# Four batches of x loaded during the scan, and four half-batch buffers in the output projection

## The diff under test

x of batches 0 to 3 is loaded during the scan, after its last projection has been stored, into `xw`, `nT`, `stage` and `W`. These now live to the end of the kernel, and ScalarE reads x of those batches from there. `attn_out` has four buffers for half batches of `oT`, issues four such loads first, and puts x of batches 4 to 7 between the later ones. The loops of SyncE and TensorE in that stage are unrolled.

```diff
--- before.py
+++ after.py
@@ -27,6 +27,7 @@
 WIN = 64
 MB = 4
 NWIN = T // WIN
+FIRST_X = 4
 
 
 class Chain:
@@ -82,15 +83,15 @@
         }
         m["rings"] = {n: [keep.enter_context(nc.semaphore(f"ex_{n}{s}")) for s in range(8)]
                       for n in ("w_in", "x_in", "added")}
-        with ExitStack() as c:
-            w = projection_buffers(nc, c)
-            front(nc, m, w, x, ln_g, ln_b, w_qkvb, b_qkvb, lanes_dram)
-            scan(nc, m, w, x, lanes_dram, scan_dram)
+        m["x_first"] = [keep.enter_context(nc.semaphore(f"x_first{b}")) for b in range(FIRST_X)]
+        w = projection_buffers(nc, keep)
+        front(nc, m, w, x, ln_g, ln_b, w_qkvb, b_qkvb, lanes_dram)
+        scan(nc, m, w, x, lanes_dram, scan_dram)
         m["x"] = sb("x_again", [P, TILES, D])
         m["bounds"] = sb("bounds", [TILES, 2, E])
         m["CT"] = sb("ct", [TILES, E, P], BF16)
         m["WGU"], m["WD"] = sb("wgu", [P, 8, 2, KC, F]), sb("wd", [FH, 8, 2, D])
-        attn_out(nc, m, x, scan_dram, w_out, b_out)
+        attn_out(nc, m, w, x, scan_dram, w_out, b_out)
         route(nc, m, router_w, w_gate, w_up, w_down, ws_gate_up, ws_down, rows_dram, counts_dram, out)
         rings = m["rings"]
         experts(nc, m, rings, w_gate, w_up, w_down, rows_dram, counts_dram, out)
@@ -113,7 +114,16 @@
 
     return {n: c.enter_context(nc.sbuf_tensor("pj_" + n, shape, F32)) for n, shape in (
         ("W", [P, KC, PROJ]), ("bias", [P, PROJ]), ("gain", [P, KC]), ("off", [P, KC]),
-        ("nT", [P, 2, KC, B, P // 2]), ("xw", [P, B, D]))}
+        ("nT", [P, 2, KC, B, P // 2]), ("xw", [P, B, D]), ("stage", [P, 2, PROJ]))}
+
+
+def first_x(w, b):
+
+    if b == 0:
+        return w["xw"][:]
+    if b == 1:
+        return w["nT"].rearrange("p u k b t -> p (u k b t)").rearrange("p (n d) -> p n d", d=D)
+    return w["stage" if b == 2 else "W"].rearrange("p k f -> p (k f)").rearrange("p (n d) -> p n d", d=D)
 
 
 def by_head(ap, half):
@@ -367,7 +377,7 @@
         oT = sb("oT", [P, P])
         ow = sb("ow", [P, 2, HD, WIN])
         zero = sb("zero", [P, HI * HD])
-        stage = sb("stage", [P, 2, PROJ])
+        stage = w["stage"]
         S = [pb(f"S{h}", [P, 512]) for h in range(2)]
         DU = [pb(f"DU{h}", [P, 512]) for h in range(2)]
         pj = pb("pj", [P, GN])
@@ -480,6 +490,12 @@
                     window(p, s)
             for s in range(2):
                 window(NWIN // 2 - 2, s, x_loads=False)
+            sp.wait_ge(pj_ready, PROJECTED * 8 + 2)
+            sp.wait_ge(tp_ready, PROJECTED * PAIRS_OF_B + 1)
+            for k in range(2):
+                sp.wait_ge(lanes_out[k], PROJECTED * 64 + 1)
+            for b in range(FIRST_X):
+                sp.dma_start(first_x(w, b), x[b].rearrange("(n p) d -> p n d", p=P)).then_inc(m["x_first"][b], 16)
             for s in range(2):
                 window(NWIN // 2 - 1, s, lane_loads=False, project=False, x_loads=False)
             for s in range(2):
@@ -1042,7 +1058,7 @@
             window(NWIN - 1, 1, last=True)
 
 
-def attn_out(nc, m, x, scan_dram, w_out, b_out):
+def attn_out(nc, m, w, x, scan_dram, w_out, b_out):
 
     with ExitStack() as c:
         def sb(name, shape, dt=F32):
@@ -1055,14 +1071,16 @@
             return sems[-1]
 
         W, bias = sb("w_out_sb", [P, KC, D]), sb("bias", [P, D])
-        oT, eps = sb("oT", [P, 2, KC, GN]), sb("eps", [P, 1])
+        NH_O = 2 * B
+        RO = 4
+        oT, eps = sb("oT", [P, RO, KC, GN]), sb("eps", [P, 1])
         ps = [c.enter_context(nc.psum_tensor(f"ao_ps{k}", [P, 512], F32)) for k in range(4)]
         w_in, x_scaled, x_biased, y_ready, bank_free, stat, chain, need_sqrt, have_sqrt, eps_ready = map(sem, (
             "w_in", "x_scaled", "x_biased", "y_ready", "bank_free", "stat", "chain", "need_sqrt", "have_sqrt",
             "eps_ready"))
-        o_in = [sem("o_in0"), sem("o_in1")]
+        o_in = [sem(f"o_in{k}") for k in range(RO)]
         prime(nc, sems)
-        x_in = [c.enter_context(nc.semaphore(f"ao_x_in{b}")) for b in range(B)]
+        x_in = m["x_first"] + [c.enter_context(nc.semaphore(f"ao_x_in{b}")) for b in range(FIRST_X, B)]
         block = c.enter_context(nc.Block())
 
         @block.sync
@@ -1070,38 +1088,36 @@
             sp.dma_start(W[:], w_out.rearrange("(k p) f -> p k f", p=P)).then_inc(w_in, 16)
             sp.dma_start(bias[:], b_out.rearrange("(o f) -> o f", o=1).broadcast_to([P, D])).then_inc(w_in, 16)
 
-            def load(b, s):
-                sp.dma_start(oT[:, s], scan_dram[bass.ds(b, 1), :, s * GN:(s + 1) * GN]
-                             .rearrange("o (c p) t -> p (o c) t", p=P)).then_inc(o_in[s], 16)
+            def load(h):
+
+                b, s = h // 2, h % 2
+                sp.dma_start(oT[:, h % RO], scan_dram[b:b + 1, :, s * GN:(s + 1) * GN]
+                             .rearrange("o (c p) t -> p (o c) t", p=P)).then_inc(o_in[h % RO], 16)
 
             def load_x(b):
                 sp.dma_start(m["x"][:, b * BT:(b + 1) * BT, :], x[b].rearrange("(n p) d -> p n d", p=P)
                              ).then_inc(x_in[b], 16)
 
-            load_x(0)
-            for s in range(2):
-                load(0, s)
-            for b in range(1, B):
-                load_x(b)
-            with sp.Fori(0, B - 1) as b:
-                for s in range(2):
-
-                    sp.wait_ge(y_ready, b * 8 + 4 * (s + 1) + 1)
-                    load(b + 1, s)
+            for h in range(RO):
+                load(h)
+            for h in range(NH_O - RO):
+                if h < B - FIRST_X:
+                    load_x(h + FIRST_X)
+                sp.wait_ge(y_ready, (h + 1) * GT + 1)
+                load(h + RO)
 
         @block.tensor
         def _(pe):
             pe.wait_ge(w_in, 33)
-            with pe.Fori(0, B) as b:
-                for s in range(2):
-                    pe.wait_ge(o_in[s], b * 16 + 16 + 1)
-                    for r in range(GT):
-
-                        pe.wait_ge(bank_free, b * 8 + (4 * s + r + 1) + 1)
-                        for k in range(KC):
-                            last = pe.matmul(ps[r][:, 0:D], oT[:, s, k, r * P:(r + 1) * P], W[:, k, :],
-                                             start=k == 0, stop=k == KC - 1)
-                        last.then_inc(y_ready, 1)
+            for h in range(NH_O):
+                pe.wait_ge(o_in[h % RO], (h // RO + 1) * 16 + 1)
+                for r in range(GT):
+
+                    pe.wait_ge(bank_free, h * GT + r + 2)
+                    for k in range(KC):
+                        last = pe.matmul(ps[r][:, 0:D], oT[:, h % RO, k, r * P:(r + 1) * P], W[:, k, :],
+                                         start=k == 0, stop=k == KC - 1)
+                    last.then_inc(y_ready, 1)
 
         @block.gpsimd
         def _(pool):
@@ -1122,7 +1138,8 @@
                     xt = m["x"][:, bass.ds(n, 1), :].rearrange("p o d -> p (o d)")
 
                     at = r * B + b
-                    act.activation(xt, xt, ACT.Identity, bias=m["shift1"][:, bass.ds(at, 1)],
+                    source = first_x(w, b)[:, r, :] if b < FIRST_X else xt
+                    act.activation(xt, source, ACT.Identity, bias=m["shift1"][:, bass.ds(at, 1)],
                                    scale=m["rs1"][:, bass.ds(at, 1)]).then_inc(x_scaled, 1)
             act.wait_ge(eps_ready, 2)
             act.wait_ge(need_sqrt, 2)
```

## What the kernel has to compute

```python
h = _layernorm(x)                                  # attention's input
normed = _layernorm(h) * ln_g + ln_b
q, k, v, beta = split(normed @ w_qkvb + b_qkvb)    # 16 heads of 16
scan_out = delta_rule_scan(q, k / |k|, v, sigmoid(beta))   # 1024 steps, 8 x 16 lanes
x = x + h + scan_out @ w_out + b_out               # the output projection
x = x + moe(_layernorm(x))                         # routing, 64 experts, top 8, a shared expert
```

## Baseline

| | us |
|---|---|
| time, median of 3 (lowest to highest) | 2265.64 (2264.15 to 2266.48) |
| the profiled execution's own time / its span | 2264.68 / 2263.0 |
| last store of the scan issued | 1523.28 |
| first transfer of the output projection issued (W) | 1529.16 |
| x of batch 0 issued / first two `oT` halves issued | 1530.11 / 1530.58 |
| x of batches 1 to 7 issued | 1531.82 for 20.28 |
| third to fifth `oT` half issued | 1552.47 for 17.39 |
| `oT` issue to landing, min/median/max | 3.7/3.8/10.0 |
| ScalarE, one tile scaled / GpSimd, one tile biased | 0.592 / 0.739 (eight in 4.04 / 5.50) |
| last statistics of the stage begin | 1620.53 (two, 0.74 long) |

### One profiled run, no edit

One profiled execution on the slowest core, in us unless ns is written; L12 is line 12 of the kernel. 1 busy time (PEld: TensorE's weight loads), 2 busy tenths in 40 slices (PEclk: granted clock), 3 DMA queues, 4 the chain that ended last, 5 costly groups with the idle time before them and its releaser, 6 DMA issues. The chain is left out here.

```text
span 2263.0 us, 39645 instructions
## 1 busy us (share of the span) xinstructions
PE 1829.9 (81%) x11264; PEld 1443.1 (64%) x11264; DVE 1697.7 (75%) x4155; ACT 848.0 (37%) x2348; POOL 1320.5 (58%) x1025
## 2 busy tenths in 40 slices
PE   6588988988989989889889887765688886777775
PEld 3476776766867767768677676654555553656664
DVE  6699999899988988989989989973544455555452
ACT  2245444445444544544534433225133331222221
POOL 0587877867868768678777787747000000455554
PEclk9699999999999999999999999996889999898888
DMA  8213112213022122120311220007252123677774
GB/s 235 95 24 94 57 38 85 57 40 94 22 74 75 38 67 79 35 76 22 93 57 38 71 61 10 10 10 230 91 144 84 66 79 86 147 176 173 171 172 77
DMA packets 280790, 189.69 MB, mean 84 GB/s; under 512 B 177696, under 2 KB 272032, under 8 KB 278560
## 3 DMA queue, kind: packets, MB, share of 16 engines
q1 hardware_dynamic: 261040, 161.28, 24.6%
q0 software_dynamic: 12288, 18.88, 4.9%
q10 hardware_dynamic: 7280, 7.34, 1.0%
HBM read 116.92 MB, written 70.55 MB: 83 GB/s over the span
## 5 line engine op out<-in xcount | busy, mean ns | idle before, releaser
L650 PE MATMUL sc_S<-sc_outer,ident 128*128 128x128 f32 x4096 | 596.5, 293 | 204.7 <-DVE sc_outer L1010 166.5
L650 PEld LDWEIGHTS sc_S<-sc_outer,ident 128*128 128x128 f32 x4096 | 513.4, 198 | 352.7 <-issue 181.4
L874 POOL TENSOR_TENSOR sc_sqp<-sc_Sc,sc_lanes 128x1024 f32<-128x1024 f32 x256 | 518.4, 2025 | 137.6 <-ACT sc_Sc L559 135.3
L986 DVE TENSOR_REDUCE sc_DU<-sc_prod 128x32 f32<-128x544 f32 x512 | 370.5, 724 | 41.0 <-DVE sc_prod L974 37.2
L974 DVE TENSOR_TENSOR sc_prod<-sc_S,sc_lanes 128x512 f32<-128x512 f32 x512 | 350.9, 685 | 54.8 <-PE sc_S L650 32.8
L1010 DVE TENSOR_TENSOR sc_outer<-sc_DU,sc_lanes 128x512 f32<-128x512 f32 x512 | 352.9, 689 | 17.1
L559 ACT COPY sc_Sc<-sc_S 128x128 f32<-128x128 f32 x512 | 191.5, 386 | 393.0 <-DVE sc_prod L974 392.6
L856 POOL TENSOR_TENSOR sc_uq<-sc_U,sc_KQ 128x256 f32<-128x256 f32 x256 | 197.0, 769 | 162.4 <-ACT sc_U L508 162.4
L657 PE MATMUL sc_OT<-ident,sc_sqp 128*128 128x128 f32 x2048 | 270.0, 276 | 0.0
L657 PEld LDWEIGHTS sc_OT<-ident,sc_sqp 128*128 128x128 f32 x2048 | 238.1, 144 | 0.0
L704 PE MATMUL sc_pj<-pj_W,pj_nT 128*128 128x512 f32 x448 | 237.1, 612 | 0.7 <-ACT sc_pj L529 0.7
(11 more groups left out here) (187 smaller groups left out, 2834.7 us busy)
## 6 DMA issues: line engine op xcount, KB each, us to landing
sc_lanes<-lanes_dram SPq DMA_DIRECT2D x16, 2048.0 KB, 8.1
lanes_dram<-sc_stage SPq DMA_DIRECT2D x112, 256.0 KB, 4.1
wgu<-in_L_ffn_w_gate_dram SPq DMA_DIRECT2D x64, 192.0 KB, 3.0
wgu<-in_L_ffn_w_up_dram SPq DMA_DIRECT2D x64, 192.0 KB, 3.6
wd<-in_L_ffn_w_down_dram SPq DMA_DIRECT2D x64, 192.0 KB, 3.7
rows_dram<-rt_rows SPq DMA_DIRECT2D x16, 640.0 KB, 3.3
scan_dram<-sc_ow SPq DMA_DIRECT2D x16, 512.0 KB, 4.2
x_again<-in_L_attn_x_dram SPq DMA_DIRECT2D x8, 1024.0 KB, 12.2
```

Source lines behind the costliest of these rows:

```text
L650: last = pe.matmul(S[h][:, 0:HI * HD].rearrange("p (i j) -> p i j", j=HD), m["ident"][:], outer[:, h, :, t, :], start=False, stop=t == MB ...
L874: pool.tensor_tensor(sqp[:, g, :, r].rearrange("p j (t i) -> p j t i", i=HD), Sc[:, b % RS].rearrange("p j (o i) -> p j o i", o=1) .broadc ...
L986: v.tensor_reduce(diff[b % 2][:, h], prod[:, b % 2, half[h]], AX.X, ALU.add, negate=True).then_inc(step[h], 1)
```

## On the chip

Faster: a run takes 1.1% less time than it did.

The changed kernel takes 2241.49 us (median of 4, 2239.26 to 2243.33) where the kernel before took 2264.89 us (2263.36 to 2266.48): ratio 0.9894, 95% interval 0.9872 to 0.9916. Measured once more, on one chip, 2238.96 stands against 2266.77 us: ratio 0.9887 (0.9861 to 0.9914). The first profiled execution took 2242.6 us, its span is 2240.9 us.

What follows compares the result with a forecast made beforehand. The output projection was taken as bound in turn by transfers, TensorE at half clock, then VectorE at 0.86 us a tile. Savings of about 4.5, 13.5, 2.5 and 3.5 us sum to 24 us: 2241.5 us, range 2237 to 2248.

Steps and rivals of the forecast that it cites:

- the four places of the gain: Output projection: earlier first add, no idle behind x, half clock paid once, no waits between batches; sum 24 us.
- The hole after batch 0: Output projection: TensorE's 13.89 us idle behind seven x transfers closes with four half-batches issued first; about 13.5 us.
- The start: Output projection: first half-batch of oT no longer queues behind 1 MB of x, landing near 1534, not 1538.54; about 4.5 us.
- The second spell at half clock: Output projection: TensorE's restart at half clock, first four tiles some 2.5 us late, is paid once instead of twice.
- The batch boundaries: Output projection: TensorE's 0.59 us wait per batch for a load needing its buffer, hidden by four buffers; about 3.5 us.
- the 6.9 us for VectorE's: Output projection: a batch is bound by VectorE's add and statistics, 8 x 0.86 = 6.9 us, against 7.8 now.
- the loop of VectorE: Output projection: part of the 0.9 us a batch takes beyond 6.9 us is VectorE's loop and stays.
- Later stages only move earlier: After the output projection: stages start earlier and are otherwise unchanged; no separate size given.
- unrolled code that starves TensorE of instructions: Output projection: instruction fetch starves, stage keeps its old length, some 5 us more, 2271 us; slower given 0.02.
- The early loads cost the scan nothing: Scan's last two windows: four early x loads, 4 MB, meet only 10 GB/s of traffic and nothing waits; 0 us.

## Review

### Why the prediction was right, and which of its terms were off

The prediction was 2241.5 us from a sum of 24 us, within 2237 to 2248; the kernel took 2241.49 and in a second measurement 2238.96 us. **The main cause is the queue of transfers in the output projection.** That stage went from 97.8 to 70.3 us (97.7 to 70.7 the second time). In it, TensorE no longer stands 13.9 us behind x of seven batches for the third half-batch of oT (the scan's output, transposed), is not delayed at each batch, and starts earlier. In time the change brings 23.4 us in the first measurement and 27.8 in the second. The prediction named the four places of the gain rightly; three of their sizes were off, and so was the engine that sets the pace.

**What each part does.** Length of the stage, one trace of each partial kernel, and the time that each saves:

| kernel | stage, us | less than before | time saved, us |
|---|---|---|---|
| before | 97.8, 97.7 | | |
| four x loads during the scan, nothing else | 86.1 | 11.7 | 10.9 |
| the queue's order alone, two buffers, no early x | 83.0 | 14.9 | 11.6 |
| changed, but two buffers | 79.1 | 18.7 | 9.8 |
| four buffers and the order, no early x | 78.1 | 19.7 | 12.6 |
| changed | 70.3, 70.7 | 27.5, 27.0 | 23.4, 27.8 |

By time the four partial kernels can't be told apart (their executions lie between 2248 and 2258 us), and the last three of them save 3 to 9 us less in time than in the stage. Their traces have the scan at 1465 to 1468 and the routing at 297 to 298 us, where the first trace before has 1464 and 292. So the order within the table rests on single traces of the stage, and where the 9 us of the two-buffer kernel went is not settled.

**The hole after batch 0, forecast as 13.5 us gone: right.** Before, seven x loads of 1 MB were queued ahead of the next half of oT; TensorE idled 13.89 us. The delay has two parts. SyncE was held until 1552.10 us by issuing the seven loads, so the half was issued at 1552.47, though its buffer was free some 7 us earlier (the add of batch 0's fourth tile began at 1545.51). It then landed after 10.0 us, where 3.8 is the median. With the order of the queue changed and nothing else it idled 0.51 us there; with the four early loads and nothing else, 7.52 us. While the hole lasted, the transfers ran at 354 GB/s (1550 to 1562 us). The seven loads alone are 7.34 MB, or 20.7 us at that rate. The Trainium skill, *DMA: Bandwidth & Descriptors*, section "Specifications", gives about 358 GB/s as a core's share of HBM. The 354 lie close to it, but the measurement decides, and the same core moved 376 GB/s from 1537 to 1541 us: the transfers ran near the fastest rate that these traces show, and the figure is no hard limit here. The Trainium skill's same page, section on queues, rings and completion order, says that each DMA engine consumes a ring's descriptors in order. The trace agrees: a half load landed in 3.7 us at best and in 10.0 us behind x.

**The start, forecast as 4.5 us earlier: too large, 3.0 measured.** The first add came 12.0 us after the stage's first transfer before and comes after 9.0 now (12.2 and 9.2 the second time). The forecast had the first half of oT land 3.8 us after its issue. It took 5.5 us (1531.23 to TensorE's start at 1536.69), behind the weights and the bias and with three other halves requested right behind it. What made it longer is not shown: with only two halves issued first, and an x load behind them, it was 5.8 us (1532.58 to 1538.36).

**The second spell at half clock, forecast as 2.5 us gone and one spell kept: its size about right, but the spell that was kept became shorter too.** From the first add to the first add of the third batch the kernel before needed 33.6 us (1541.22 to 1574.86) and the changed one 14.4 (1539.34 to 1553.76). Less the hole that is 5.3 us, where 2.5 for the clock and 0.6 for one boundary had been counted. Roughly, the rows divide it so: 2.9 us for the spell after the hole (TensorE's start to the first add 2.40 us instead of the 1.44 of the next batch, then 4.47 us for three more tiles instead of 2.58), 1.6 us for the first spell (first to fourth add 4.29 us before, 2.68 now), and 0.9 for the boundary. The forecast's own working gives only 1.7 us (4.3 less 2.6), not the 2.5 that it put into the sum. The first spell was nearly free in the changed kernel: the granted clock is 0.50 from 1536 to 1538, 0.61 from 1538 to 1540 and 1.00 after that, so that from the second add on they are 0.84 to 0.87 us apart. Before, it was still 0.53 from 1541 to 1545, after a start at 1538.54. Whether the earlier return belongs to the change is open. It came in both traces of the changed kernel and in neither of the kernel before, but also with nothing but the queue's order changed (first to fourth add 2.90 us), and not in the changed kernel with two buffers, where the second and third add were 1.34 and 1.68 us behind the one before. The Trainium skill, *TensorE: Matmul & The Clock Gate*, Part 1, says that the moment of this switch varies from run to run of one kernel. Here it differs between kernels; two traces of one kernel differ by at most 0.3 us in these four adds.

**The batch boundaries, forecast as 0.6 us each, 3.5 in all: too small.** The last six batches took 45.3 us to the last add (1574.86 to 1620.19) and take 40.1 (1553.76 to 1593.82), 5.3 less, and with the 0.9 above the boundaries brought some 6.2 us. A batch went from 7.8 to 6.9 us. **The prediction took the 6.9 us for VectorE's, 8 tiles of 0.86; that step was wrong, and its number right by luck.** In the changed kernel TensorE is busy for 41.40 of 41.40 us over six batches, 32 matmuls in 6.90 us, and VectorE for 36.08. Where finished tiles wait for it VectorE does one in 0.69 us (1563.62 to 1564.31 in the kernel with four buffers and the new order but no early x). The two engines need nearly the same, so the forecast length held. But it had kept 0.3 of the 0.9 us for the loop of VectorE: that loop costs VectorE 0.27 to 0.30 us of idle time at a boundary, which it makes up, since it is not the engine that all wait for. Nearly all of the 0.9 us was TensorE's late load. With two buffers and unrolled code a late batch takes 7.5 to 7.6 us, with two buffers and loops 7.75, so the buffers are worth about 0.7 us of it and the unrolling of TensorE's and SyncE's loops together about 0.2.

**"Later stages only move earlier": right in substance, but their lengths vary by more than was allowed for.** The terms inside the stage add up to 27.5 us, not 24. In the first pair of traces 5.4 us of it seemed to be given back: scan 2.0, routing 3.3, experts 1.0 us longer, the start 0.9 shorter. The unchanged kernel's own routing measured 292.3 and then 298.0 us, though, and the changed one's 295.6 and 293.9. One group of routing takes 15.8 us at a granted clock of 1.00, 17.5 at 0.90 and 19.2 at 0.82, and such spells lie at different places in each trace. The hit at 2241.5 us therefore owes something to luck, to two errors that cancel: 3.5 us too little in the stage, and, as far as single traces show, a first measurement with a few more slow spells outside it. The way in which the prediction could have failed, unrolled code that starves TensorE of instructions, did not come about: once started, TensorE was never idle in the stage.

**"The early loads cost the scan nothing": not refuted.** They were on their way from 1367 to about 1384 us, and nothing waited for them. From there to the scan's last store four traces with such loads took 155.3 to 157.6 us and four without 154.4 to 156.0; the two longest had a lower granted clock in the last window (0.95 for 1.00). The scan is 1 to 2 us longer in both traces of the changed kernel than in both of the kernel before, but just as much longer with the early loads taken out (1466.2 and 1465.2 us against 1464.3). What makes this 1 to 2 us stays open.

### What to carry to other kernels

Where one queue feeds several consumers, read the order of its issues against the order of need: moving bulk loads behind the small ones that come next cut a 13.9 us hole to 0.5 us without any memory. A buffer that can be refilled only when its consumer is done costs whatever part of the landing time the other buffer does not cover (here 3.6 us and more against 3.45 us of matmuls, some 0.7 us a batch) unless a further buffer covers it. With that covered, the stage runs at the busiest engine's own pace (here TensorE's 6.90 us a batch). Which engine that is, its share of busy time tells and the spacing of another engine's work does not: VectorE's adds came every 0.86 us because TensorE's tiles did. Early loads into buffers that an earlier stage has finished with are worth having for the first consumer: here 7.8 us of the stage on top of the order and the buffers (78.1 to 70.3 us).

### What the runs showed of the hardware that was not expected

- The return of TensorE to its higher clock (granted 0.5 to 1.0) came some 3 us after its first matmul in the changed kernel and some 6 us after it before, and in the changed kernel with two buffers, whose matmuls are the same, it came late again.
- The same stage of the same kernel took 292.3 us in one execution and 298.0 in another, by spells at the lower clock (a group of routing 15.8, 17.5 or 19.2 us). Over a whole kernel, differences of 3 us are better judged by the length of one stage, which repeated within 0.4 us where no such spell fell into it.
- Four loads of 512 KB issued within 2.5 us, behind 384 KB of weights and bias: the first landed after 5.5 us, where the fastest of the stage took 3.7.
- Issuing loads held the issuing engine: seven of 1 MB took SyncE 20.3 us and four of them 10.5, and what stood behind them in its program could not be issued before.
- VectorE did a 128x256 add and its statistics in 0.69 us a tile where its inputs were ready, with 0.42 us shown for each of the two instructions.
